# Attention's mixed rows divided after 32-by-32 transposes on VectorE, and the experts' rows combined on GpSimd

**Trace summary.** How to read it: one execution, slowest core, us unless ns; L and a number is a source line. 1 busy time by engine, 2 the same in 40 slices (tenths; PEclk the granted TensorE clock), 3 DMA queues, 4 the chain that set the end, 5 groups by cost and what they waited for, 6 DMA issues and landing times.

```text
span 1428.1 us, 30153 instructions
## 1 busy us (share of the span) xinstructions
PE 1335.6 (94%) x10668; PEld 1061.2 (74%) x10668; DVE 914.4 (64%) x3139; ACT 514.5 (36%) x1096; POOL 659.7 (46%) x806
## 2 busy tenths in 40 slices
PE   7899999999999999899999889999998978999985
PEld 6788889888888888766666556666665646888875
DVE  5566525555555655599998788888888762433356
ACT  2122122222222222333333355555554533444431
POOL 3356513333333332455554144544544454677772
PEclk9999999999999999999999999999999999999998
DMA  9611152111111114600000201010110001233377
GB/s 327 235 45 42 43 179 71 46 52 46 45 49 49 46 47 158 184 1 0 0 0 0 67 24 46 24 46 24 46 39 16 10 2 44 94 104 100 116 235 240
DMA packets 78006, 105.18 MB, mean 74 GB/s; under 512 B 12485, under 2 KB 65605, under 8 KB 77651
## 3 DMA queue, kind: packets, MB, share of 16 engines
q1 hardware_dynamic: 59472, 64.27, 13.7%
q0 software_dynamic: 18400, 39.14, 8.7%
HBM read 64.93 MB, written 38.44 MB: 72 GB/s over the span
## 4 chain that ended last, share of the span: by engine, by line
PE 79%; DVE 10%; POOL 4%; issue 4%; DMA 1%; ACT 1%; SPq 0%; DVEq 0%; POOLq 0%
PE score L1902 45%; PE mixed L1902 18%; PE side L1902 11%; DVE score L1740 3%; PE side L2131 2%; POOL y_rows L871 2%; DVE ARENA L1748 1%; PE side L1912 1%; PE mixed L2340 1%; POOL XN L863 1%; POOL sh_dn L863 1%; DVE WGU L1740 1%; POOL ARENA L836 1%; DMA XN<-xn_rows,slot_tok 1%; DVE stats L1180 1%
## 5 line engine op out<-in xcount | busy, mean ns | idle before, releaser
L863 POOL DMA_INDIRECT XN<-xn_rows,slot_tok x106 | 108.2, 1020 | 242.0 <-PE side L2131 194.4
L1740 DVE CUSTOM_DVE_ANT_0 score<-score,future_b 128x128 f32<-128x128 f32 (+1 forms) x512 | 167.4, 389 | 55.3 <-PE score L1902 54.9
L871 POOL DMA_INDIRECT y_rows<-sh_gu,slot_row x144 | 144.5, 1004 | 90.0 <-ACT sh_gu L1051 52.0
L899 POOL TENSOR_SCALAR_AFFINE_SELECT ARENA<-ARENA 128x256 f32<-128x256 f32 x256 | 103.5, 428 | 163.8 <-ACT ARENA L1091 163.0
L1902 PE MATMUL score<-xT,HT 128*128 128x128 f32 x912 | 168.1, 276 | 0.0
L1091 ACT ACTIVATE ARENA<-score 128x768 f32<-128x768 f32 x128 | 104.0, 812 | 145.6 <-PE score L1902 145.5
L1902 PE MATMUL score<-ARENA 32*128 32x256 f32 (+1 forms) x2048 | 127.1, 354 | 22.2 <-DVE WGU L1740 7.7
L1902 PEld LDWEIGHTS score<-xT,HT 128*128 128x128 f32 x912 | 135.0, 193 | 0.0
L836 POOL TENSOR_TENSOR ARENA<-tri_le,DT 128x1024 bf16<-128x1024 bf16 x48 | 90.2, 1893 | 87.7 <-PE mixed L1902 34.6
L1051 ACT ACTIVATE sh_gu<-mixed 128x256 f32<-128x256 f32 x144 | 55.3, 384 | 207.6 <-PE mixed L1902 207.6
L1506 DVE TENSOR_TENSOR HT<-sh_gu,score 128x128 f32<-128x128 f32 (+1 forms) x135 | 61.5, 455 | 92.9 <-issue 46.9
(11 more groups left out here) (305 smaller groups left out, 2884.7 us busy)
## 6 DMA issues: line engine op xcount, KB each, us to landing
WGU<-in_gu SPq DMA_DIRECT2D x8, 1024.0 KB, 16.6
WGU<-y_rows SPq DMA_DIRECT2D x32, 256.0 KB, 3.1
ARENA<-y_rows SPq DMA_DIRECT2D x32, 256.0 KB, 4.2
xn_rows<-XN SPq DMA_DIRECT2D x24, 256.0 KB, 2.1
X<-in_u SPq DMA_DIRECT2D x16, 256.0 KB, 4.4
ARENA<-in_dn SPq DMA_DIRECT2D x8, 512.0 KB, 7.1
x_parked<-X SPq DMA_DIRECT2D x4, 1024.0 KB, 8.9
X<-x_parked SPq DMA_DIRECT2D x4, 1024.0 KB, 11.6
```

The lines of the kernel that those rows point to most:

```text
L863: x["got"][j % ring].mark(eng.indirect_dma_start(XG[j % ring], None, xn_rows[l], bass.IndirectOffsetOnAxis(slot_tok[:, col:col + 1], 0)))
L871: x["out"][j % YRING[l]].mark(eng.indirect_dma_start(y_rows[g], bass.IndirectOffsetOnAxis(slot_row[:, col:col + 1], 0), yo(l, j), None))
L899: ins = eng.affine_select(out=m, in_=m, compare_op=ALU.is_ge, fill=0.0, base=0, pattern=[[0, 2], [1, P]], channel_multiplier=-1)
L1740: ins = eng.tensor_tensor_reduce(s, s, future, -1.0, BIG, ALU.add, ALU.min, NM[:, c, j, at:at + 1])
```

**Old kernel.**

| | before |
|---|---|
| median of 3 runs | 1429.81 us (1426.87 to 1432.24) |
| profiled execution | 1429.91 us, span 1428.1 us |
| busy share of the span | PE 94%, PEld 74%, VectorE 64%, ScalarE 36%, GpSimd 46% |
| attention loop, 880 to 940 us | of 60 us: PE 57.06, VectorE 49.37, ScalarE 34.99, GpSimd 27.77 |
| one turn of the loop | 23.1 us: L1759 runs once a turn, 16 times, first start 840.5, last start 1187.7 us |
| GpSimd's product L846, 128x256 f32 | 733 ns |
| VectorE waiting for scores, L1740, from 760 to 1100 us | 37.8 us in 71 waits |

**Task.**

```python
def _L1_attn_ref(x, w_qkv, w_o):
    qkv = (x @ w_qkv).reshape(b, t, 3, H, DH)
    q, k, v = (qkv[:, :, 0], qkv[:, :, 1], qkv[:, :, 2])
    scores = jnp.einsum('bqhd,bkhd->bhqk', q, k) * scale
    scores = jnp.where(causal[None, None], scores, -jnp.inf)
    attn = jax.nn.softmax(scores, axis=-1)
    out = jnp.einsum('bhqk,bkhd->bqhd', attn, v).reshape(b, t, d)
    return out @ w_o

def body(acc, we):                       # layer 0's experts
    wg, wd, cw = we
    h = _silu_and_mul(x @ wg) @ wd
    return (acc + cw[:, None] * h, None)

x = x + _L0_attn_ref(xn, ...) + _L0_ffn_ref(xn, ...)
xn = _layernorm(x, axis=-1)
x = x + _L1_attn_ref(xn, ...) + _L1_ffn_ref(xn, ...)
```

**Modification.** The weighed rows are turned by VectorE itself, in blocks of 32 by 32, out of PSUM into `OR`. There the reciprocals of the sums are taken and the product is made in the order of the heads, and a third VectorE transpose writes `OT`, which `project_out` reads. TensorE's twelve transposes a sequence and ScalarE's three copies go, and `w_o` is read with its rows in the order of the reference. For sequences 2 to 15, GpSimd multiplies the expert rows by their weights in place and adds them to `X`; sequences 0 and 1 are still combined by VectorE. GpSimd's part of the layer norm moves one step later in the turn.

```diff
--- before.py
+++ after.py
...
     PT = [aa.take(4, HALVES, P) for _ in range(2)]
-    ON = aa.take(CH, AH, DH)
+    ON = aa.take(KD, SEQ)
     VA = [wa.take(CH, AH, 2 * DH) for _ in range(2)]
...
     YF = [[fa.take(CH, D) for k in range(TOPK)] for u in range(YDEEP)]
-    OR = sh_gu[:, :, :].rearrange("p k n -> p (k n)")[:, 0:GROUPS * SEQ].rearrange("p (g t) -> p g t", g=GROUPS)
+    OR = sh_gu[:, :, :].rearrange("p k n -> p (k n)")[:, 0:GROUPS * SEQ].rearrange("p (k n) -> p k n", k=KD)
...
             ("q", 0, None), ("qc", 0, None), ("k", 0, None), ("kc", 0, None), ("v", 0, None), ("vc", 0, None),
-            ("pv", 4, "tensor"), ("m", 0, None), ("qp", 0, None), ("oc", 0, None), ("otr", 1, "tensor"),
-            ("on", 2, "vector"), ("ot", 1, "tensor"), ("otc", 0, None), ("wo", 1, "tensor"), ("add", 0, None),
+            ("pv", 4, "tensor"), ("m", 0, None), ("qp", 0, None), ("mt", 2, "vector"),
+            ("ot", 0, None), ("wo", 1, "tensor"), ("add", 0, None),
             ("comb", 2, "vector")):
...
     A["cchain"] = Chain(sem("a_combine_chain"), CH)
-    A["rchain"] = Chain(pair_chain, 1, NSEQ)
+    A["rchain"] = Chain(sem("a_sum_chain"), 2)
+    A["pchain"] = Chain(sem("a_combine_pool_chain"), 2, -2)
     A["y"] = [[ev(f"a_y{u}{k}", 0, 16) for k in range(TOPK)] for u in range(2)]
...
     FC = ev("fin_done")
-    FCH = Chain(pair_chain, 1, 2 * NSEQ)
+    FCH = Chain(pair_chain, 1, NSEQ)
...
+        def combine_scale(r, k):
+            A["y"][r.u][k].wait(eng, r.i)
+            for c in range(CH):
+                y = (Y1, Y2)[k][r.u][:, c, :]
+                ins = eng.tensor_scalar(y, y, cw[k][:, r.n * CH + c:r.n * CH + c + 1], None, ALU.mult)
+            if k == TOPK - 1:
+                A["pchain"].start(eng, r.n)
+                A["pchain"].mark(ins)
+
+        def combine_add(r, k):
+            A["pchain"].wait(k + 1)
+            if r.n == 2 and k == 0:
+                M["add"].wait(eng, NSEQ - 1)
+                A["comb"].wait(eng, 1)
+            xs = X[:, r.n * CH:(r.n + 1) * CH, :].rearrange("p c d -> p (c d)")
+            ins = eng.tensor_tensor(xs, xs, (Y1, Y2)[k][r.u].rearrange("p c d -> p (c d)"), ALU.add)
+            if k < TOPK - 1:
+                A["pchain"].mark(ins)
+            else:
+                A["comb"].mark(ins)
+
         def attention(c, a, b, d):
...
                     causal(r, i, h)
-                if step == 4 and c:
+                if c and c.n > 1 and step < 4:
+                    (combine_scale if step < 2 else combine_add)(c, step % 2)
+                if step == 5 and c:
                     norm_stage(1, c)
...
-        def o_copy(r):
-            A["ot"].wait(eng, r.n)
-            A["wo"].wait(eng, r.n, 1)
-            A["otc"].mark(act(OT.rearrange("p k t -> p (k t)"), bank[5], ACT.Copy))
-
         def v_copy(r):
...
-        def mixed_copy(r, half):
-            A["pv"].wait(eng, r.n * GROUPS + 2 * half + 1)
-            A["otr"].wait(eng, r.n, 1)
-            A["oc"].mark(act(OR[:, 2 * half:2 * half + 2, :].rearrange("p g t -> p (g t)"), bank[6 + half], ACT.Copy))
-
         def q_copies(r, m):
...
                 ffn_silu(1, of(0))
-            if o:
-                o_copy(o)
             if o and not d:
...
                 exps(d, 2, 1)
-                mixed_copy(d, 0)
             if b and not a:
...
                 exps(b, 0, 1)
-            if d:
-                mixed_copy(d, 1)
             if a:
...
+        def turn_mixed(r, half):
+            A["pv"].wait(eng, r.n * GROUPS + 2 * half + 1)
+            A["mt"].mark(eng.transpose(OR[:, half, :], bank[6 + half]))
+
+        def sums(r):
+            ch = A["rchain"]
+            A["mt"].wait(eng, 2 * r.n + 1)
+            ch.start(eng, r.n)
+            ch.mark(eng.reciprocal(SR, OR.rearrange("p k (g z) -> p (k g) z", z=ROWS)[:, :, DH]))
+
         def normalise(r):
             ch = A["rchain"]
-            A["otr"].wait(eng, r.n)
-            A["ot"].wait(eng, r.n, 1)
-            parts = mixed[:, :, :].rearrange("p c (g z) -> p (c g) z", z=ROWS)
-            ch.start(eng, r.n)
-            ch(eng.reciprocal(SR, parts[:, :, DH]))
+            ch.wait(1)
+            A["wo"].wait(eng, r.n, 1)
+            for k in range(KD):
+                rows = OR[:, k, :].rearrange("p (e b z) -> p e b z", e=2, z=ROWS)[:, :, :, 0:DH]
+                ins = tt(ON[:, k, :].rearrange("p (b e d) -> p e b d", e=2, d=DH), rows,
+                         SR[:, k * AH:(k + 1) * AH].rearrange("p (e b) -> p e b", e=2).unsqueeze(3).broadcast_to(
+                             [P, 2, SEQ // ROWS, DH]), ALU.mult)
+            ch(ins)
             ch.end()
-            A["on"].mark(tt(ON.rearrange("p c h d -> p (c h) d"), parts[:, :, 0:DH],
-                            SR.unsqueeze(2).broadcast_to([P, CH * AH, DH]), ALU.mult))
+            A["ot"].mark(eng.transpose(OT.rearrange("p k t -> p (k t)"), ON.rearrange("p k t -> p (k t)")))
...
                 maxima(b, 0, 0)
+            if o:
+                turn_mixed(o, 1)
             if d:
                 shift(d, 1)
+            if o:
+                sums(o)
             if a and b and b.v == 1:
...
                 maxima(b, 0, 1)
-            if c and c.n > 1:
-                combine(c, [0])
+            if o:
+                normalise(o)
             if b and not a:
...
                 maxima(b, 1, 0)
-            if c and c.n > 1:
-                combine(c, [1])
             if b:
...
                 maxima(b, 3, 0)
+            if d:
+                turn_mixed(d, 0)
             if c:
...
                 maxima(b, 3, 1)
-            if d:
-                normalise(d)
             if a and a.n == NSEQ - 1:
...
-        def turn_out(r, d):
-            A["on"].wait(eng, r.n)
-            if d:
-                A["qp"].wait(eng, 2 * d.n + 1)
-            for c in range(CH):
-                for k in range(KD):
-                    ins = eng.transpose(bank[5][:, k * SEQ + c * P:k * SEQ + (c + 1) * P],
-                                        ON[:, c, k * AH // 2:(k + 1) * AH // 2, :].rearrange("p h d -> p (h d)"), ident[:, :])
-            A["ot"].mark(ins)
-
-        def project_out(r, c):
+        def project_out(r, c, d):
             if c == 0:
-                A["otc"].wait(eng, r.n)
+                A["ot"].wait(eng, r.n)
+                if d:
+                    A["qp"].wait(eng, 2 * d.n + 1)
             for k in range(KD):
...
         def weigh(r, i):
+            if i % 2 == 0:
+                A["mt"].wait(eng, 2 * r.n + i // 2, 2)
             for h in range(2):
...
             A["m"].mark(ins)
-
-        def turn_mixed(r):
-            A["oc"].wait(eng, 2 * r.n + 1)
-            for i in range(GROUPS):
-                for c in range(CH):
-                    ins = eng.transpose(mixed[:, c, i * P:(i + 1) * P], OR[:, i, c * P:(c + 1) * P], ident[:, :])
-            A["otr"].mark(ins)
...
                 A["vc"].wait(eng, d.n)
-                A["on"].wait(eng, d.n, 1)
                 weigh(d, 0)
...
                 ffn_up(1, of(0))
-            if o:
-                turn_out(o, d)
             if o and not d:
...
             if o:
-                project_out(o, 0)
+                project_out(o, 0, d)
             if b and not a:
...
             if o:
-                project_out(o, 1)
+                project_out(o, 1, d)
             scores(0, now(2), held(3))
...
                 keys(a, 1)
-            if d:
-                turn_mixed(d)
         eng.wait_ge(s_fill, 5)
...
         sh_dn0=L0_ffn_shared_down, qkv=L1_attn_w_qkv,
-        w_o=np.asarray(L1_attn_w_o).reshape(KD, 4, 2, DH, D).transpose(0, 2, 1, 3, 4).reshape(D, D), gate1=np.asarray(L1_ffn_gate_w).T,
+        w_o=L1_attn_w_o, gate1=np.asarray(L1_ffn_gate_w).T,
         wg1=L1_ffn_wg, wu1=L1_ffn_wu, wd1=L1_ffn_wd, sg1=L1_ffn_sg, su1=L1_ffn_su, sd1=L1_ffn_sd)
```

**Effect.** The edit cost 2.9% of the run time.

The change makes the kernel slower: 1472.97 us median (1468.58 to 1474.31, 8 runs) against 1430.6 us of the kernel before beside it, a ratio of 1.0292 with a 95% interval of 1.0275 to 1.031, or 42 us. The profiled execution has a span of 1470.3 us.

The account below looks back on a forecast made before the run. The ring of scores and maxima was taken to pace each turn: minus 0.3, plus 0.3, 0.4 and 0.1 is plus 0.5 us in about 15 turns, 7 us, less some 2 us for drain: 1435 us, between 1410 and 1451 us.

Parts of the forecast that it names:

- the likeliest case: Whole kernel: slower by over 0.5%, chance 0.39, against 0.31 for faster by over 0.5% and 0.30 for within 0.5%.
- may end its sum just as the statistics want it: Attention loop, layer 1: GpSimd gets some 4.6 us more a turn and its sum may just meet the statistics, plus 0.1 us.
- The ring of scores and maxima: Layer 1's attention loop: a score batch waits until VectorE takes the maxima of its half; a step lasts 2.5 us, eight 19.8.
- Where the eight transposes had stood: TensorE's transposes of L2340 (1.03 us a turn): the ring leaves TensorE about 0.3 us short there, so that much is won.
- The places of the new VectorE work: VectorE in the attention loop: added work is about the same sum as what goes, so where it stands decides.
- ahead of the shift: First new VectorE transpose, before the shift a batch waits for: plus 0.65 us, neighbouring slack may return half; 0.3 counted.
- Product and transpose ahead of the second group's maxima: VectorE, before the maxima of the second group: they take 0.4 us a turn more than the combining they replace.
- a shorter drain: A term outside the sum per turn: some 2 us taken off the 7 us loss.
- The strongest way to the other side: TensorE's own work sets most steps; two thirds of 1.7 us a turn come back, 18 us, giving 1412 us; no separate chance.

**Why the prediction was wrong.**

The forecast was 1435 us, between 1410 and 1451 us; the kernel took 1472.97 us. The direction of the likeliest case was right, the size was wrong by 38 us, and one step of the argument made nearly all of it. In what follows a turn is the attention loop's work for one sequence; it has eight steps, each from one batch of score matmuls to the next.

**The main cause is GpSimd's combining, not the transposes.** With only the combining moved to GpSimd the kernel took 1472.4 us (ratio 1.0272); with only the transposes changed it took 1440.9 us (ratio 1.006). The products and sums make GpSimd late, VectorE's layer norm statistics wait for it (1.75 us in the turn looked at, 20.0 us in 12 waits), the copy of the router logits stands behind the statistics, and TensorE's queries wait for that copy. TensorE idles 2.58 us in the turn looked at, against 0.74 us in the same kind of turn before, and the work behind runs at 1.2 GHz for some 3 us, so that eight matmuls take 3.56 instead of 1.96 us. The step of the loop with the queries grew from 3.39 to 6.28 us and the next from 2.72 to 3.22 us, 3.39 of the 4.09 us that a turn grew.

**The step that failed: GpSimd "may end its sum just as the statistics want it: 0.1 us".** Two things in it were off. The work was put at 4.6 us a turn and measured 6.6 us (1.83 + 2.27 + 1.27 + 1.26). The forecast took 4.6 us from GpSimd's known product, 0.73 us for 256 columns, but at that rate throughout the four products and two sums would come to 5.8 us. With 1.46 us for each sum, only 0.42 us are left in the 4.6 us for each of the four products with a number per row, about what a selection takes. A sum took 1.27 us; such a product took 0.93 us in the median, and some took up to 1.37 us. The 2.0 us that were not counted are more than the 1.75 us that the statistics waited. And the delay was priced by its own length, while what it costs is set by who stands behind it: VectorE works in order, so a late sum holds the logits' copy though the copy needs nothing of it, then TensorE, then TensorE's clock. Putting the copy ahead of the statistics, with GpSimd as late as in the change, gave 19 us back (1454.2 us); in the turns where the queries need the copy alone the matmuls took 1.99 us again. Ordering GpSimd's work so that the sum came in time brought the step back to 3.39 us.

The Trainium skill, in "TensorE: Matmul & The Clock Gate", "Part 1: The HAM clock gate", says that TensorE's clock has two levels, 1.2 and 2.4 GHz, and falls to the lower one when the engine has been idle. The trace agrees: the granted clock was 0.50 of full speed from 885.5 to 887.2 us, after the idle 2.58 us, and 1.00 before it. But the fall did not follow every such wait: behind one of 2.51 us, in the kernel with the copy ahead, the clock stayed at 1.00.

**How the loss divides between waiting and the clock.** Over eight turns TensorE's idle time ahead of the queries grew from 0.54 to 2.33 us in the mean, and the eight matmuls from 1.98 to 3.08 us; the next step grew by 0.50 us. So a turn lost about 1.8 us to the wait and 1.6 us to the slow clock. Two turns of the kernel with the copy ahead show the clock's price by itself: behind waits of 2.51 and 2.52 us the step lasted 5.34 us at a granted clock of 1.00 and 7.03 us at 0.53. And a part of the loss does not go through TensorE's queries. With the copy ahead, a turn whose queries need the copy alone was still 1.22 us longer in this step (4.43 against 3.21 us), as VectorE's next maxima stand behind the late statistics; in the change that kind of turn lost 3.46 us in this step and the next.

**The ring of scores and maxima was right.** A batch of scores may overwrite its half of the banks only when VectorE has taken the maxima there; from this the forecast said that TensorE's removed transposes (1.7 us a turn) would not come back. In the kernel with the transposes alone, TensorE's work fell by these transposes and the turn grew from 23.08 to 24.50 us. Where the eight transposes had stood the forecast was 0.3 us won, and 0.19 us were.

**The places of the new VectorE work were right, the sizes near.** One new VectorE transpose stands ahead of the shift, the sum into the masked queries for which a score batch waits. There 0.65 us was expected, half of it given back; the step grew by 0.47 us. With the transpose moved behind the shift the step shrank by 0.60 us to 3.16 us, but the next took 0.38 us of it back, and a turn gained 0.30 us. Product and transpose ahead of the second group's maxima were expected to cost 0.4 us more than the combining they replace, and that step grew by 0.34 us in the change. A transpose of 512 columns took 0.71 us (expected 0.65), a product 0.41 us at the least and 0.50 us in the median with the combining on VectorE (expected 0.42). The 2 us taken off for a shorter drain stood on no row; from the last batch of scores to the end the trace has 244.9 us after and 247.0 us before, but 247.0 us with the transposes alone too, so this term stays open.

**The strongest way to the other side did not hold.** It had TensorE's own work set most steps, 1412 us. No kernel with the transposes on VectorE had a median under 1436 us.

**What stays open.** Why the clock fell behind one wait of 2.5 us and not behind another was not looked into. And with GpSimd's sum in time and VectorE relieved of the combining (1443.0 us), a turn still took 23.89 us against 23.08; VectorE's idle time did not turn into shorter steps, and which order of its work would do that was not tried.

**What to carry to other kernels.**

Work moved to an engine that looks half idle has to be timed at its place: add up what that engine does between the moment its inputs are there and the moment its result is wanted, and look at who stands in order behind the one that waits, related or not. Behind a wait of TensorE of 2 to 3 us look at the granted clock as well; here a fall nearly doubled the price, though not every such wait brought one. And where several engines alternate in a ring, work taken off one of them in its slack buys little: here 0.19 us of 1.7 us.

**What the hardware showed that was not expected.**

A VectorE product of two SBUF operands, 128x256, took 0.41 us at the least and up to 4.17 us while GpSimd ran selections and sums on SBUF without a gap; it ended only when GpSimd paused. With the sums moved away from the products, the longest product took 0.94 us. The Trainium skill, in "SBUF — State Buffer", "Who interferes with whom", says that a VectorE instruction with two SBUF inputs contends with a GpSimd instruction that reads SBUF, and that one waits for the other's whole instruction. The trace agrees, by the overlap in time. The trace adds that the wait was not for one instruction: the product was not done until a pair of selections (1.01 us), a sum (1.26 us), another pair of selections (0.76 us) and another sum (1.25 us) were over.

GpSimd's product of 128x256 with one number per row took 0.93 us in the median, 2.3 times the 0.40 us that VectorE took for an operation of the same kind and size in the layer norm (L1209, with two numbers per row), while GpSimd's selection on the same number of elements took 0.41 us. The Trainium skill, in "GPSIMD Engine Reference", "Engine selection", calls GpSimd's elementwise work with one input roughly line-rate; for this operation the measurement differs, and it decides.
